# A new order of transposes and second layer in the first steps of an expert pipeline, and the rotation's adds on GpSimd

**Trace summary.** The page is one execution under the profiler, slowest core; times in us unless marked ns, Lnnn a source line. Parts: engine busy times, 40 slices in busy tenths (PEclk is TensorE's granted clock), DMA queues, the critical chain, the costliest instruction groups (busy, mean ns, idle before and its releaser), DMA issues.

```text
span 563.2 us, 12338 instructions
## 1 busy us (share of the span) xinstructions
PE 503.6 (89%) x3417; PEld 469.4 (83%) x3418; DVE 346.1 (61%) x884; ACT 269.7 (48%) x573; POOL 296.3 (53%) x276
## 2 busy tenths in 40 slices
PE   0485767898699999999999999999999999999993
PEld 0484756798699999989999999999999999999992
DVE  4978788887445375466645565555736563755651
ACT  4788968234333534535344444545353445344431
POOL 3114678788422676387347732775268525743233
PEclk9999999999899999999999999999999999999997
DMA  4896544356832207406431452237222632042213
GB/s 119 259 349 203 184 163 129 105 184 193 253 54 40 41 22 208 57 19 178 84 47 29 148 115 38 38 101 150 50 38 56 178 66 40 22 59 33 27 19 40
DMA packets 41745, 58.25 MB, mean 103 GB/s; under 512 B 5504, under 2 KB 35328, under 8 KB 41568
## 3 DMA queue, kind: packets, MB, share of 16 engines
q0 software_dynamic: 18208, 35.27, 27.5%
q1 hardware_dynamic: 23168, 22.38, 13.4%
q10 hardware_dynamic: 320, 0.04, 0.0%
HBM read 32.40 MB, written 25.28 MB: 102 GB/s over the span
## 4 chain that ended last, share of the span: by engine, by line
PE 56%; POOL 10%; issue 8%; DVE 5%; ACT 5%; DMA 2%; ACTq 1%; DVEq 1%; SPq 0%; POOLq 0%
PE ps L1230 25%; PE ps L1267 19%; PE ps L1269 10%; POOL sent_rows L482 8%; POOL wts L528 3%; PE ps L1212 2%; DVE hid_hi L1041 2%; ACT hid L688 1%; DVE y_raw L1064 1%; DVE y_raw L1067 1%; DMA sent_rows<-rows,slot_u 1%; DMA got<-sent_rows 1%; ACT wts L718 1%; ACT h_t L597 1%; ACT z L585 1%
## 5 line engine op out<-in xcount | busy, mean ns | idle before, releaser
L1230 PE MATMUL ps<-hin_hi,wts 128*128 128x256 f32 x1184 | 220.4, 284 | 3.2 <-issue 1.7
L1267 PE MATMUL ps<-wts,hid_hi 128*128 x592 | 211.8, 398 | 0.5 <-DVE y_raw L1067 0.5
L515 POOL DMA_INDIRECT out_dram<-y,dest x74 | 117.9, 1593 | 164.4 <-ACT y L707 143.9
L1230 PEld LDWEIGHTS ps<-hin_hi,wts 128*128 128x128 f32 x1184 | 185.6, 190 | 4.3 <-issue 3.7
L1230 PE MATMUL ps<-hin_lo,wts 128*128 128x256 f32 x592 | 166.8, 282 | 0.0
L1269 PE MATMUL ps<-wts,hid_lo 128*128 x592 | 166.4, 281 | 0.0
L688 ACT ACTIVATE hid<-ps,b 128x256 f32<-128x256 f32 x296 | 113.5, 489 | 71.3 <-DVE dest L1018 59.8
L1267 PEld LDWEIGHTS ps<-wts,hid_hi 128*128 128x128 f32 x592 | 112.0, 189 | 26.5 <-issue 0.8
L1230 PEld LDWEIGHTS ps<-hin_lo,wts 128*128 128x128 f32 x592 | 112.6, 190 | 0.0
L707 ACT ACTIVATE y<-y_raw,gate 128x256 f32<-128x256 f32 x74 | 37.8, 510 | 155.8 <-DVE y_raw L1067 155.8
L1269 PEld LDWEIGHTS ps<-wts,hid_lo 128*128 128x128 f32 x592 | 112.2, 189 | 0.0
(11 more groups left out here) (181 smaller groups left out, 369.6 us busy)
## 6 DMA issues: line engine op xcount, KB each, us to landing
stage<-in_L_cond_exp_w_dram POOLq DMA_DIRECT2D x14, 1024.0 KB
got<-sent_rows SPq DMA_DIRECT2D x37, 265.0 KB, 3.2
xin<-in_x_dram SPq DMA_DIRECT2D x8, 512.0 KB, 5.6
out_dram<-xr SPq DMA_DIRECT2D x8, 512.0 KB, 3.6
sent_rows<-pad_rows SPq DMA_DIRECT2D x9, 265.0 KB, 4.2
out_dram<-y,dest POOLq DMA_INDIRECT x74, 3.9
hid<-in_L_cond_exp_w_dram POOLq DMA_DIRECT2D x1, 1024.0 KB, 8.3
first_w<-in_L_cond_exp_w_dram POOLq DMA_DIRECT2D x1, 1024.0 KB, 10.4
```

The costliest lines, as they stand in the source:

```text
L515: nc.gpsimd.indirect_dma_start(out=out, out_offset=bass.IndirectOffsetOnAxis(ap=dest[:, i, r:r + 1], axis=0), in_=y[:, i % 2, r, :], in_of ...
L1230: last = nc.tensor.matmul(hid_ps[:, k // 2, (k % 2) * ET:(k % 2 + 1) * ET], wts[:, off:off + P], part[:, i, tokens], start=(c == 0 and w = ...
L1267: nc.tensor.matmul(y_ps[r], hid_hi[:, i, tokens], w_sides[:, bass.ds(slot, 1), :, cols], start=(k == 0), stop=(k == FC - 1), skip_group_ch ...
```

**Old kernel.**

| what | value |
|---|---|
| time, median of 3 runs | 564.86 us (564.48 to 565.61) |
| time of the profiled execution | 564.91 us |
| its span in the trace | 563.2 us |
| mean granted clock of TensorE | 0.988 |
| TensorE busy (matmul) | 503.6 us, 89% |
| VectorE, ScalarE, GpSimd busy | 346.1, 269.7, 296.3 us |
| first matmul of the first expert tile | 108.29 us |
| wait of the transposes for a tile's rows, 0 to 160 us | 4.3 us, one time |

**Reference program.**

```python
# rotation
out = jnp.stack([x0 * ct + x1 * st, -x0 * st + x1 * ct, x2 * cp + x3 * sp, -x2 * sp + x3 * cp], axis=-1)
...
mu = x.mean(-1, keepdims=True)
var = x.var(-1, keepdims=True)
h = (x - mu) * jax.lax.rsqrt(var + 1e-05) * ln_g + ln_b
m_t = h.mean(1, keepdims=True)
v_t = h.var(1, keepdims=True)
h_norm = (h - m_t) * jax.lax.rsqrt(v_t + 1e-08)
...
h = h_norm * gamma[:, None, :] + beta[:, None, :]
h_flat = h.reshape(-1, D)
probs = jax.nn.softmax(h_flat @ router_w, axis=-1)
gates, idx = jax.lax.top_k(probs, TOPK)
gates = gates / gates.sum(-1, keepdims=True)
...
hid = jax.nn.relu(jnp.einsum('nd,edf->nef', h_flat, exp_w1) + exp_b1)
eout = jnp.einsum('nef,efd->ned', hid, exp_w2) + exp_b2
y = jnp.einsum('ned,ne->nd', eout, combine)
return x + y.reshape(x.shape)
```

**Patch.** In steps 2 and 3 the transposes of tile s move between the two halves of the second layer of tile s-2; in step 4 they come after it; in step 5 the second layer comes first, then the transposes, then the first layer. ScalarE and VectorE follow with orders of their own. On VectorE the copies of a tile's bias, gates and destinations (`tile_meta`) move from the split of the hidden layer to the making of the low rows, one step earlier. For pairs 1 to 4 GpSimd makes the two adds of the rotation instead of VectorE. The load of expert 2's weights moves from behind the last send to behind the first tile's output adds.

```diff
@@ -326,9 +327,9 @@
             full = [g for g in range(len(GROUPS) - 1) if GROUPS[g][-1] == n - 2]
             return full[0] + 1 if full else 0
 
-        def first_before_next(s):
-
-            return isinstance(s, int) and 2 <= s <= 4
+        def at(s, *steps):
+
+            return isinstance(s, int) and s in steps
 
         def later(s, tile):
...
@@ -465,13 +466,23 @@
             nc.gpsimd.iota(thresholds[:], pattern=[[ET, N // ET]], base=0, channel_multiplier=0,
                            allow_small_or_imprecise_dtypes=True).then_inc(consts, 1)
 
-            pool.wait_ge(rotated, 2)
+            def rotate_side(n):
+
+                xo, side = (v.rearrange("p i (g r) -> p (i g) r", r=2) for v in (xr[:, n % 3], z[:, n % 2]))
+                pool.wait_ge(scaled, 2 * (n + 1))
+                pool.wait_ge(rotated, n)
+                nc.gpsimd.tensor_tensor(xo[:, :, 0], xo[:, :, 0], side[:, :, 1], ALU.add)
+                nc.gpsimd.tensor_tensor(xo[:, :, 1], xo[:, :, 1], side[:, :, 0], ALU.subtract).then_inc(rotated, 1)
+
+            rotate_side(1)
             pool.dma_start(hid[:].rearrange("p (c f) -> p c f", c=DC),
                            exp_w1[0].rearrange("(c p) f -> p c f", p=P)).then_inc(first_w_in, 16)
             pool.dma_start(first_w2[:].rearrange("p (c d) -> p c d", c=FC),
                            exp_w2[0].rearrange("(c p) d -> p c d", p=P)).then_inc(first_w_in, 16)
-            pool.wait_ge(rotated, 4)
+            rotate_side(2)
+            rotate_side(3)
             load_expert(1)
+            rotate_side(4)
 
             for g, pairs in enumerate(GROUPS):
@@ -483,8 +494,6 @@
                                 out=sent, out_offset=bass.IndirectOffsetOnAxis(ap=slot_u[:, k, i:i + 1], axis=0),
                                 in_=rows[:, i, :], in_offset=None).then_inc(rows_sent[n % RB], 16)
 
-            pool.wait_ge(w_ready, 2)
-            load_expert(2)
 
             for i in range(3):
                 pool.wait_ge(x_out[i], 16 * len(range(i, PAIRS, 3)))
@@ -516,6 +525,9 @@
                             out=out, out_offset=bass.IndirectOffsetOnAxis(ap=dest[:, i, r:r + 1], axis=0),
                             in_=y[:, i % 2, r, :], in_offset=None, compute_op=ALU.add).then_inc(added[p], 16)
 
+                    if isinstance(t, int) and t == 0:
+                        pool.wait_ge(w_ready, 2)
+                        load_expert(2)
                     split = pool.value_load(table[0:1, T_SPLIT, bass.ds(t, 1)], min_val=0, max_val=1)
                     with pool.If(split > 0):
@@ -691,13 +703,7 @@
                                 if k % 2 == 1:
                                     last.then_inc(hid_read, 1)
 
-                if first_before_next(s):
-                    evict()
-                    round_rows()
-                else:
-                    round_rows()
-                    evict()
-                if exists(s, 2):
...
@@ -716,6 +722,24 @@
                             slot = act.value_load(table[0:1, T_SLOT, bass.ds(t, 1)], min_val=0, max_val=1)
                             act.wait_ge(stage_in, (e + 2) * 32)
                             nc.scalar.copy(wts[:, bass.ds(slot * (2 * WE), WE)], stage[:]).then_inc(w_high, 1)
+
+                if at(s, 2, 3):
+                    evict()
+                    round_rows()
+                    scale_out()
+                elif at(s, 4):
+                    evict()
+                    scale_out()
+                    round_rows()
+                elif at(s, 5):
+                    scale_out()
+                    round_rows()
+                    evict()
+                else:
+                    round_rows()
+                    evict()
+                    if exists(s, 2):
+                        scale_out()
 
             tile_loop(act, step)
@@ -809,9 +833,10 @@
             def rotate(n):
 
                 xo, side = (v.rearrange("p i (g r) -> p (i g) r", r=2) for v in (xr[:, n % 3], z[:, n % 2]))
-                dve.wait_ge(scaled, 2 * (n + 1))
-                nc.vector.tensor_tensor(xo[:, :, 0], xo[:, :, 0], side[:, :, 1], ALU.add)
-                nc.vector.tensor_tensor(xo[:, :, 1], xo[:, :, 1], side[:, :, 0], ALU.subtract).then_inc(rotated, 1)
+                if n > BY_POOL:
+                    dve.wait_ge(scaled, 2 * (n + 1))
+                    nc.vector.tensor_tensor(xo[:, :, 0], xo[:, :, 0], side[:, :, 1], ALU.add)
+                    nc.vector.tensor_tensor(xo[:, :, 1], xo[:, :, 1], side[:, :, 0], ALU.subtract).then_inc(rotated, 1)
                 dve.wait_ge(rotated, n + 1)
 
@@ -1025,14 +1050,14 @@
                             dve.wait_ge(hin_high, s + 1)
                             nc.vector.tensor_tensor(hin_lo[:, i, :], hin_ps[i], hin_hi[:, i, :],
                                                     ALU.subtract).then_inc(hin_low, 1)
+                            if later(s, 1):
+                                e = dve.value_load(table[0:1, T_EXPERT, bass.ds(s, 1)], min_val=0, max_val=E - 1)
+                                tile_meta(s, i, u % UNROLL, e, later(s, UNROLL))
 
                 def split_hid():
                     if exists(s, 1):
                         with if_real(dve, s - 1, sure):
-                            t, i, k = s - 1, (u - 1) % 2, (u - 1) % UNROLL
-                            if later(s, 2):
-                                e = dve.value_load(table[0:1, T_EXPERT, bass.ds(t, 1)], min_val=0, max_val=E - 1)
-                                tile_meta(t, i, k, e, later(s, 1 + UNROLL))
+                            t, i = s - 1, (u - 1) % 2
                             if later(s, 3):
                                 dve.wait_ge(l2_done, (t - 1) * ETB)
                             for h in range(2):
@@ -1043,17 +1068,7 @@
                                 nc.vector.tensor_tensor(hid_lo[:, i, cols], hid[:, cols], hid_hi[:, i, cols],
                                                         ALU.subtract).then_inc(hid_low, 1)
 
-                if first_before_next(s):
-                    split_hid()
-                    low_rows()
-                else:
-                    low_rows()
-                    split_hid()
-                if isinstance(s, int) and s == 1:
-                    dve.wait_ge(w_high, 2)
-                    low_first(slice(2 * WE, 2 * WE + DC * FF), stage[:, 0:DC * FF])
-                    low_first(slice(2 * WE + DC * FF, 3 * WE), stage[:, DC * FF:WE]).then_inc(w_ready, 1)
-                if exists(s, 2):
+                def sum_out():
                     with if_real(dve, s - 2, sure):
                         t, i = s - 2, (u - 2) % 2
                         e = dve.value_load(table[0:1, T_EXPERT, bass.ds(t, 1)], min_val=0, max_val=E - 1)
@@ -1067,6 +1082,29 @@
                             nc.vector.tensor_tensor(y_raw[:, i, r, :], y_ps[r][:, 0, :], y_raw[:, i, r, :],
                                                     ALU.add).then_inc(y_biased, 1)
 
+                if at(s, 1):
+                    low_rows()
+                    split_hid()
+                    dve.wait_ge(w_high, 2)
+                    low_first(slice(2 * WE, 2 * WE + DC * FF), stage[:, 0:DC * FF])
+                    low_first(slice(2 * WE + DC * FF, 3 * WE), stage[:, DC * FF:WE]).then_inc(w_ready, 1)
+                elif at(s, 3):
+                    split_hid()
+                    low_rows()
+                    sum_out()
+                elif at(s, 4):
+                    split_hid()
+                    sum_out()
+                    low_rows()
+                elif at(s, 5):
+                    sum_out()
+                    low_rows()
+                    split_hid()
+                else:
+                    low_rows()
+                    split_hid()
+                    if exists(s, 2):
+                        sum_out()
 
             step(0, 0, True)
             tile_meta(0, 0, 0, 0, False)
@@ -1247,13 +1285,7 @@
                                 with pe.Else():
                                     first_layer(1, w_ready, need)
 
-                if first_before_next(s):
-                    first()
-                    turn_rows()
-                else:
-                    turn_rows()
-                    first()
-                if exists(s, 2):
+                def second(between=None):
                     with if_real(pe, s - 2, sure):
                         t, i = s - 2, (u - 2) % 2
                         slot = pe.value_load(table[0:1, T_SLOT, bass.ds(t, 1)], min_val=0, max_val=1)
@@ -1270,6 +1302,25 @@
                                                         w_sides[:, bass.ds(slot, 1), 0, cols],
                                                         start=False, stop=(k == FC - 1), skip_group_check=True)
                             last.then_inc(l2_done, 1)
+                            if between is not None and r == 0:
+                                between()
+
+                if at(s, 2, 3):
+                    first()
```

(23 more changed lines are left out.)

**Forecast.** From the first expert tile on, TensorE was taken to bound the kernel. A gain of 8.3 us less 0.7 for the rotation made 7.6 us net, giving 557.2 us, range 554.3 to 560.6.

**After the run.** Slower: a run takes 3.4% more time than it did.

The changed kernel takes 582.65 us (580.83 to 584.71), the kernel before 564.45 us (561.29 to 565.61) in the same comparison: a ratio of 1.0338, 95% interval 1.030 to 1.038, so about 18 us slower where 7.6 us less had been forecast. The profiled execution has a span of 582.3 us against 563.2; TensorE's matmuls are busy for 508.3 us against 503.6, and GpSimd for 315.7 against 296.3.

What follows compares the result with a forecast made beforehand.

Steps and rivals of the forecast that it cites:

- The second layer ahead of tile 4's transposes and VectorE's new order bring 8.3 us: Start of the expert part: with two TensorE holes gone, work behind 151.8 shrinks by 7.66 + 0.67 = 8.3 us.
- the forecast 151.2: Expert part: without both holes TensorE comes to tile 4's transposes at about 151.2, as the rows land.
- the hole of 1.72 us ahead of tile 2's first layer: Smaller TensorE hole: VectorE split tile 1 before making tile 2's low rows; the new order makes them first.
- rows at 151.75: Tile 4's rows, for which TensorE had waited 4.3 us, land at 151.75, as in the kernel before.
- the full clock behind them: Second layer behind tile 4's transposes: of its 7.66 us an estimated 2 us was the low clock.
- Tile 4's rows land as before: Start of the expert part: the sum kept the landing of tile 4's rows at 151.75.
- The rotation on GpSimd costs 0.3 to 1 us, as ScalarE sets the pace for pairs 2 and 3: Routing part: GpSimd makes the adds, ScalarE sets the pace for pairs 2 and 3, last sends end 0.3 to 1 us later.
- 3.7 us a pair: Routing part: estimated price of GpSimd's adds, 1.85 us for 512 elements and 3.7 us a pair.
- the hand-over that the forecast had at 1.6 to 2.4: Routing part, pair 1: products ready just before VectorE wants them, so the start slips by some 1.6 to 2.4 us.
- GpSimd's pause ahead of the second group: GpSimd's gap of 1.66 us before the second group of sends takes up the rest but for 0.3 to 1 us.
- The strongest way to slower: GpSimd shares memory access badly, 8 us a pair; routing and sends slip over 10 us; about 567 us; slower 0.08.

**Why the prediction was wrong.**

The main cause of the slowdown, shown by a run, is the copy of a tile's bias, gates and destinations (`tile_meta`) one step earlier. It overwrites buffers that the output adds of four tiles earlier still read, so it waits for them. At six changes of expert GpSimd issues those adds only after sixteen pieces of new weights; VectorE then stood still for 8.3 us on average (49.8 us in six waits), the hidden layer's split stood behind it, and TensorE ran dry, once for 3.79 us with a mean granted clock of 0.67 in the ten microseconds around it. With the copy late again from tile 4 on the kernel took 570.19 us instead of 582.65; in the kernel without GpSimd's rotation the same edit took off 12.6 us, from 575.01 to 562.41. So some 12.5 of the 49.8 us of waiting reached the kernel's time. This is the forecast's largest miss: its sum had no term for the moved copy.

Point by point:

- *The second layer ahead of tile 4's transposes and VectorE's new order bring 8.3 us.* The mechanism was right, the size was not. With the new order alone (the rotation on VectorE, the copy late again from tile 4 on, the load of expert 2 behind the last send) the kernel took 558.31 us against 565.39 for the kernel before, a gain of 7.1 us. In its trace TensorE came to tile 4 at 151.46 (153.22 less its wait of 1.76), near the forecast 151.2; the hole of 1.72 us ahead of tile 2's first layer is gone. But the forecast counted on rows at 151.75 and on the full clock behind them. The rows landed at 153.17, and the low clock wasn't avoided in the traced execution: it came behind the transposes (granted clock 1.00 from 152 to 154 us, 0.51 from 154 to 156), and the second layer there took 7.4 us instead of 5.65. That execution took 560.45 us; whether the clock fell in the three faster ones, 557.64 to 558.37 us, no trace shows. In the changed kernel TensorE waited 4.4 us for the rows and the transposes themselves ran at the low clock (1.12 us). Its schedule still gained 5.9 us on the kernel before between tile 4 and tile 6, about one second layer at full clock (5.65 us).
- *Tile 4's rows land as before.* This step failed; the forecast gave the later load of expert 2 no price. This load of 2 MB, moved from behind the last send to behind the first output adds, ran together with the load of tile 4's rows, which took 8.04 us instead of 4.36. In the kernel with the new order alone the move cost 4.1 us (562.41 against 558.31); the two traces account for 2.4 us of it by tile 6, and the rest is not traced. The two loads start from different engines; the Trainium skill, in "DMA: Bandwidth & Descriptors", section "Issuing engines are not separate DMA queues", says that such transfers run on the same 16 DMA engines and interleave. The landing times of 8.18 us with the later load and 4.77 with the earlier one agree.
- *The rotation on GpSimd costs 0.3 to 1 us, as ScalarE sets the pace for pairs 2 and 3.* This step failed, too. The price of the adds was estimated too high (3.7 us a pair, measured 3.0 to 3.2), and their cost far too low: 7.6 us (582.65 against 575.01 with the rotation on VectorE again), 7.8 without the early copy. The forecast took GpSimd's and VectorE's work as independent. It isn't: while GpSimd adds, VectorE's steps of the inverse roots, 0.17 us each before, took 1.2 to 1.45 us, one for pair 1 and two each for pairs 2 and 3, ending as GpSimd's adds ended. They lie on the path that sets the pace: ScalarE waited 3.15 us for the shift of pair 2 instead of 0.83, the shift of pair 3 comes at 50.33 instead of 42.19, and the first send 8.1 us late. Of this only 1.2 us came by the hand-over that the forecast had at 1.6 to 2.4: pair 1's statistics, waiting for GpSimd's adds, start at 19.82 instead of 18.66. The next sends win 1.36 us back, since GpSimd's pause ahead of the second group shrinks from 1.66 to 0.30 us, but later sends take longer, for a reason that is not shown, and the last one starts 8.5 us late and not 0.3 to 1. That GpSimd's adds alone are enough was shown by idle adds on GpSimd in the kernel before: with nobody waiting for them it took 575.72 us against 565.22, some 2 us of the delay at the first send coming ahead of the adds, with the memsets of its tiles. The Trainium skill, in "SBUF — State Buffer", section "Who interferes with whom", says that a VectorE instruction with two SBUF inputs contends with a GpSimd instruction that reads SBUF, and that one waits for the whole of the other. The trace agrees: the two-input steps took 1.24 and 1.41 us. But two inputs are not the only case here: with one input, four normalising steps took 2.55 us instead of 1.38 and a copy of 128x32 took 1.25 instead of 0.17 beside GpSimd's adds. The statistics, also with one input, kept their 1.4 us for four, but none of them ran beside an add.
- *The strongest way to slower: GpSimd takes 8 us a pair and the kernel 567 us.* The shared access was the right place to look, but the wrong party paid: GpSimd's adds kept their 1.5 us, and VectorE's short steps became nearly as long as they. The kernel took 582.65 us, since the early copy and the later load, which this rival left out as well, came on top.

By medians the parts add up: -7.1 for the order, +4.1 for the later load, +7.7 for the rotation and +12.5 for the early copy make +17.2 us; the measured difference is 18.2. The kernel before took 564.45, 565.22 and 565.39 us in the three comparisons from which these medians come, and 0.9 of the missing 1.0 us lies in that.

**What to carry to other kernels.**

When a copy moves a step earlier, list its waits at the new place: a buffer four tiles deep may come free a step later for one kind of tile, here the tiles after a change of expert, and a wait that was always satisfied becomes one that stops the engine with the work behind it. Work given to an idle GpSimd was not free for VectorE here; look at which short steps run in that time and whether they lie on the path. And a load that moves "out of the way" is priced by what is issued next to it at its new place.

**What the runs showed of the hardware.**

Two things were not expected. A memset on GpSimd, which only writes, seems to have held up a one-input step of VectorE on 128x32: 2.33 us instead of 0.18, ending at 8.73 as the second memset ended at 8.69; the common end is the only evidence. And a short wait can be followed by the low clock: in the kernel with the new order alone, after 1.76 us without rows at tile 4 and the four transposes behind them, TensorE's mean granted clock was 0.76 from 155 to 160 us, and the first product of high halves took 0.79 us where one takes 0.39 at full clock. In the kernel before, the pause of 1.72 us ahead of tile 2's first layer had no such effect: the granted clock stayed at 1.00 from 130 to 135 us. What made the difference is not shown.
